# Group normalization and attention: the normalization's coefficients on VectorE instead of GpSimd

### What does this kernel compute?

```python
def group_norm(x, w, b):                      # x: (16, 512, 32, 32)
    xg = x.reshape(B, 32, 16, 32, 32)
    mean = xg.mean(axis=(2, 3, 4), keepdims=True)
    var = xg.var(axis=(2, 3, 4), keepdims=True)
    xn = ((xg - mean) * rsqrt(var + 1e-5)).reshape(B, 512, 32, 32)
    return xn * w + b

h = group_norm(x, gn_w, gn_b)
q, k, v = split(einsum('bchw,oc->bohw', h, qkv_w) + qkv_b, 3)
attn = softmax(einsum('bnc,bmc->bnm', q, k) / sqrt(512))
h = einsum('bnm,bmc->bnc', attn, v)
out = x + einsum('bchw,oc->bohw', h, proj_w) + proj_b
```

### Which lines change?

`norm_coefs` moves from GpSimd's list into VectorE's, in the setup and in every batch that has a next one. A Newton step is three operations there instead of four: it forms (rstd * vhalf * rstd - 1.5) * rstd, whose sign is turned back in `ha`. Twelve operations take the place of fifteen, and the constant tile `c15` goes. GpSimd keeps the reductions over partitions.

```diff
-    COEFS = 4 * NEWTON + 3
+    COEFS = 3 * NEWTON + 3
...
-        def norm_coefs(pool, b):
-            pool.wait_ge(stat, at(b, STATS, STATS))
+        def norm_coefs(dve, b):
+
+            dve.wait_ge(stat, at(b, STATS, STATS))
             k = 0
             for _ in range(NEWTON):
-                nc.gpsimd.tensor_tensor(newt[:, :], rstd[:, :], rstd[:, :], ALU.mult).then_inc(coef, 1)
...
+                wait(dve, coef, at(b, COEFS, k))
+                nc.vector.tensor_tensor(newt[:, :], rstd[:, :], vhalf, ALU.mult).then_inc(coef, 1)
+                dve.wait_ge(coef, at(b, COEFS, k + 1))
+                nc.vector.tensor_tensor(newt[:, :], newt[:, :], rstd[:, :], ALU.mult).then_inc(coef, 1)
+                dve.wait_ge(coef, at(b, COEFS, k + 2))
+                nc.vector.scalar_tensor_tensor(out=rstd[:, :], in0=newt[:, :], scalar=1.5, in1=rstd[:, :],
+                                               op0=ALU.subtract, op1=ALU.mult).then_inc(coef, 1)
+                k += 3
+            dve.wait_ge(coef, at(b, COEFS, k))
+            nc.vector.scalar_tensor_tensor(out=ha[:, :], in0=rstd[:, :], scalar=(-1.0) ** NEWTON, in1=gnw[:, :],
+                                           op0=ALU.mult, op1=ALU.mult).then_inc(coef, 1)
+            dve.wait_ge(coef, at(b, COEFS, k + 1))
+            nc.vector.tensor_tensor(hm[:, :], gmean, ha[:, :], ALU.mult).then_inc(coef, 1)
+            dve.wait_ge(coef, at(b, COEFS, k + 2))
+            nc.vector.tensor_tensor(hb[:, :], gnb[:, :], hm[:, :], ALU.subtract).then_inc(coef, 1)
...
         def pool_setup(pool):
-            nc.gpsimd.memset(c15[:, :], 1.5).then_inc(consts, 1)
...
-            norm_coefs(pool, 0)
...
         def dve_setup(dve):
             group_variances(dve, 0)
+            dve.wait_ge(small_in, 4 * 16)
+            norm_coefs(dve, 0)
             dve.wait_ge(vec_mm, 1)
             nc.vector.tensor_copy(gbias[:, :], ps[:, U_BANK, 0:CT]).then_inc(vec_out, 1)
...
         def dve_batch(dve, b, nxt, before):
             if nxt is not None:
                 group_variances(dve, nxt)
+                norm_coefs(dve, nxt)
             v_lo_half("c11", 2)
             v_lo_half("c11", 3)
             v_c22(1, 0)
...
         def pool_batch(pool, b, nxt, before):
             max_over_partitions(1)
-            if nxt is not None:
-                norm_coefs(pool, nxt)
             sum_over_partitions(0)
```

More of the change, by code:

```diff
@@ L158, in group_norm_attention @@
         dmean, dsq, dvar = (sb(n, [P, CT, SUBS]) for n in ("dmean", "dsq", "dvar"))
-        rstd, newt, c15 = (sb(n, [P, CT]) for n in ("rstd", "newt", "c15"))
+        rstd, newt = (sb(n, [P, CT]) for n in ("rstd", "newt"))
         ha, hm, hb = (sb(n, [P, CT]) for n in ("ha", "hm", "hb"))
@@ L281, in group_means @@
             if isinstance(b, int) and b == 0:
-                dve.wait_ge(consts, 2)
+                dve.wait_ge(consts, 1)
             dve.wait_ge(stat, at(b, STATS, k))
@@ L477, in pool_setup @@
                 weight_lo(pool, ws_lod_pool, 1, t)
-            norm_coefs(pool, 0)
-            pool.wait_ge(consts, 3)
+            pool.wait_ge(consts, 2)
             nc.gpsimd.partition_all_reduce(tot[:, 0, 0:P], ones[:, :], P, RMAX).then_inc(changed, 1)
```

### Where does the old version spend its time?

The page is one execution under the profiler, slowest core; times in us unless marked ns, Lnnn a source line. Parts: engine busy times, 40 slices in busy tenths (PEclk is TensorE's granted clock), DMA queues, the critical chain, the costliest instruction groups (busy, mean ns, idle before and its releaser), DMA issues.

```text
span 1982.0 us, 29119 instructions
## 1 busy us (share of the span) xinstructions
PE 1970.2 (99%) x9952; PEld 1686.0 (85%) x9952; DVE 1645.0 (83%) x2357; ACT 1001.7 (51%) x1522; POOL 288.0 (15%) x327
## 2 busy tenths in 40 slices
PE   8999999999999999999999999999999999999999
PEld 7888888888888888888888888888888888888887
DVE  7798897978879788796987979788797887979868
ACT  6564454644545545454554546445454454545542
POOL 2020110301102021020201103011020110202001
PEclk8999999999999999999999999999999999999999
DMA  5423425244152531425233252441524315252232
GB/s 202 182 106 120 148 74 198 83 143 159 32 201 80 181 120 56 177 85 201 95 106 132 101 180 96 136 152 50 201 79 159 142 35 198 84 200 97 80 112 75
DMA packets 74204, 250.61 MB, mean 126 GB/s; under 512 B 13184, under 2 KB 14208, under 8 KB 65984
## 3 DMA queue, kind: packets, MB, share of 16 engines
q1 hardware_dynamic: 73488, 248.40, 35.2%
q0 software_dynamic: 688, 1.85, 0.3%
HBM read 209.20 MB, written 40.96 MB: 126 GB/s over the span
## 4 chain that ended last, share of the span: by engine, by line
PE 95%; DVE 2%; DMA 1%; issue 0%; SPq 0%; ACT 0%; DVEq 0%; ACTq 0%
PE ps L384 32%; PE ps L385 32%; PE ps L386 32%; DMA pv_lo<-pv_keep 1%; DMA xs_b<-in_x 1%; DVE st L1038 0%; DVE acc L1049 0%; DMA pv_keep<-tot 0%; DVE bn L263 0%; DVE v_lo L1075 0%; DVE pt_lo L1056 0%; SPq L419 0%; DVE h_lo L342 0%; ACT h_hi L338 0%; PE ps L443 0%
## 5 line engine op out<-in xcount | busy, mean ns | idle before, releaser
L384 PE MATMUL ps<-pt_hi,v_hi 128*128 128x512 f32 x1024 | 399.2, 390 | 0.3 <-DVE pt_lo L1056 0.3
L385 PE MATMUL ps<-pt_lo,v_hi 128*128 128x512 f32 x1024 | 399.0, 390 | 0.0
L386 PE MATMUL ps<-pt_hi,v_lo 128*128 128x512 f32 x1024 | 398.9, 390 | 0.0
L386 PE MATMUL ps<-g_hi,h_lo 128*128 128x512 f32 x896 | 349.0, 390 | 0.0
L384 PE MATMUL ps<-g_hi,h_hi 128*128 128x512 f32 x896 | 349.0, 390 | 0.0
L385 PE MATMUL ps<-g_lo,h_hi 128*128 128x512 f32 x896 | 349.0, 389 | 0.0
L384 PE MATMUL ps<-pv_hi,h_hi 128*128 128x256 f32 x896 | 254.0, 283 | 0.0
L386 PE MATMUL ps<-pv_hi,h_lo 128*128 128x256 f32 x896 | 254.0, 284 | 0.0
L385 PE MATMUL ps<-pv_lo,h_hi 128*128 128x256 f32 x896 | 254.0, 283 | 0.0
L1235 POOL PARTITION_ALL_REDUCE tot<-acc x32 | 70.3, 2198 | 1107.8 <-DVE acc L1032 1107.8
L384 PEld LDWEIGHTS ps<-pt_hi,v_hi 128*128 128x128 f32 x1024 | 192.4, 188 | 40.1 <-DVE pt_lo L1056 0.7
(11 more groups left out here) (139 smaller groups left out, 3419.3 us busy)
## 6 DMA issues: line engine op xcount, KB each, us to landing
res<-in_x SPq DMA_DIRECT2D x31, 1024.0 KB, 5.0
pv_hi<-pv_keep SPq DMA_DIRECT2D x16, 1792.0 KB, 7.3
pv_lo<-pv_keep SPq DMA_DIRECT2D x16, 1792.0 KB, 11.2
wm_hi<-wm_keep SPq DMA_DIRECT2D x15, 1792.0 KB, 7.3
wm_lo<-wm_keep SPq DMA_DIRECT2D x15, 1792.0 KB, 11.1
xs_b<-in_x SPq DMA_DIRECT2D x17, 1024.0 KB, 5.0
xs_a<-in_x SPq DMA_DIRECT2D x16, 1024.0 KB, 4.7
ob<-in_x SPq DMA_DIRECT2D x15, 1024.0 KB, 6.9
```

What stands on the lines that cost most here:

```text
L384: nc.tensor.matmul(ps[:, bank, cs], lh, rh, start=first, stop=False, skip_group_check=seeded)
L385: nc.tensor.matmul(ps[:, bank, cs], lh, rl, start=False, stop=False, skip_group_check=seeded)
L386: return nc.tensor.matmul(ps[:, bank, cs], ll, rh, start=False, stop=last, skip_group_check=seeded)
```

### What were the times without the change?

| | |
|---|---|
| median of 3 runs | 1983.72 us (1983.49 to 1984.82) |
| the profiled execution's own time | 1983.81 us |
| its span in the profile | 1982.0 us |
| TensorE (PE) busy | 1970.2 us, 99% |
| VectorE (DVE) busy | 1645.0 us, 83% |
| ScalarE (ACT) busy | 1001.7 us, 51% |
| GpSimd (POOL) busy | 288.0 us, 15% |
| share of TensorE in the chain that ended last | 95% |
| granted clock, mean | 0.997 |

### What happened to the run time?

Change in run time: +3.0%.

The kernel takes 2043.24 us after the change (2043.05 to 2043.27, four runs) against 1983.76 us before: the ratio is 1.030, with a 95% interval of 1.029 to 1.031. It is 59.5 us slower. The forecast was 1997.0 us, with a range up to 2003.

What follows compares the result with a forecast made beforehand. The prediction took TensorE to bound the kernel, in a chain of waits from batch to batch. It summed 1983.7 + 11 (V in 15 batches) + 2.5 (setup) = 1997.3 us and predicted 1997.0 us, range 1990.0 to 2003.0.

Steps and rivals of the forecast that it cites:

- The direction: Whole kernel: slower after the change, at a chance of 0.88, against 0.03 for faster and 0.09 for no change.
- twelve dependent operations step by 0.21 to 0.22 us: VectorE, each batch: they push its program by about 2.5 us; TensorE waits about 0.74 us in V, 11 us over 15 batches.
- removes nothing from the path: GpSimd: its coefficients are ready long before ScalarE reads them, so taking them off, with the idle stretch, shortens nothing.
- VectorE falls behind by only 1.1 us: VectorE, each batch: its delay is only about 1.1 us, as it now skips short waits for TensorE.
- the outputs behind it seem to have that much room: Outputs stage, behind the values: it seems to have room for VectorE's delay of about 1.1 us.
- the setup loses 2.5 us: Setup: the block stands ahead of the copy of gbias, for which TensorE already waits, costing another 2.5 us.
- the clock as a further loss: Setup: perhaps more than 2.5 us is lost if the longer pause keeps TensorE at its lower clock.
- The rival named in the forecast: VectorE: steps under 0.15 us, or a sum otherwise in time, fit 1.76 us of room: 1986 us; no change had 0.09.

### Why was the prediction wrong?

The direction was right, and so was one of the three terms of the loss. The main cause of the measured 59.5 us is not the time of the added operations but what the move did to two other things. One is the time at which GpSimd's first sum over partitions runs: with that sum held back by a wait, and VectorE's loop moved, the kernel took 27.3 us less than with the loop moved alone. The other is the address of VectorE's loop: moving it by 64 instructions that do nothing gave back 19.0 us. The remaining 13.5 us (1996.93 against 1983.41) are VectorE's added work. Read from the stages of the batches, the three are 26.3 us (15 times 1.75 in G, the next image's first product), 20.9 us (13 times 1.33 in G and 15 times 0.24 in V, the values) and 12.3 us (15 times 0.82 in V). Differences of whole times also hold the setup, and it varies: the first image's V began at 98.95 to 103.53 us in the profiles.

- That twelve dependent operations step by 0.21 to 0.22 us and make TensorE wait 0.74 us a batch for the sum ahead of the last two products of V: the mechanism was right, and the size a little short. They step by 0.20 us; with both other terms taken away V takes 20.97 instead of 20.15 us, 0.82 us in 15 batches. In the changed kernel itself V lost 1.07 us, of which a quarter of a microsecond went when the loop was moved.
- That taking the operations off GpSimd, with the idle stretch before its sums, "removes nothing from the path" and so matters to nobody: this step failed, and it was the costliest. Behind its small operations GpSimd ran MODIFY_POOL_CONFIG, and its first sum over partitions started 5.64 us behind that, 15.9 us behind the first output matmul. Without them the sum starts at 10.3 us and runs beside the values' last two lower halves, which take 3.33 instead of 1.29 us together. Before, the same slowing (3.07 instead of 1.23 us) hit a lower half of the exponentials behind the shifts, the operations that subtract the maximum; there VectorE would otherwise have waited 2.07 us for ScalarE, so it cost nearly nothing. Ahead of the shifts it delays these, the exponentials and the normalization that wait for them, and VectorE pays the wait for ScalarE as well. The page "SBUF — State Buffer" of the Trainium skill, section "Who interferes with whom", says that a VectorE instruction with two SBUF inputs contends with a GpSimd instruction that reads SBUF, and that the order of issue decides which of the two blocks. The trace agrees in that one such operation loses about 2 us beside this sum in either kernel; that this contention is the reason was not tested apart.
- That VectorE falls behind by only 1.1 us and "the outputs behind it seem to have that much room": the outputs did, 43.55 us before and after. But the room that ran out was that of the next image's G, a stage that the forecast did not look at. VectorE's difference that ScalarE's last upper half waits for started 0.87 us ahead of G before (768.14 against 769.01) and 1.40 us behind it after (665.66 against 664.26). Only behind that upper half does ScalarE copy the start values of G's next sum, and TensorE waits 1.4 us for them.
- The length of VectorE's code was overlooked. Between two jumps of the loop the trace records 300 instructions of VectorE, its sequencer's included, instead of 275. At every jump VectorE then stands still for about 2 us, and 64 packets of some 8 KB more come in on the instruction queue, about five for each of 13 jumps. The kernel before, given 26 instructions ahead of its setup and 25 in its loop that do no work, shows the same pauses and takes 1992.68 us instead of 1983.08. The changed kernel with its loop moved by 64 instructions shows none and takes 2024.24 us. The page "Runtime: NRT & Kernel Launch" of the Trainium skill, section "Instruction fetch mechanics", has the rule: a taken branch to a place outside the window of loaded code makes the engine wait for a load. The trace agrees, with 1.94 us of idle time at the jump.
- That the setup loses 2.5 us: it does not. TensorE's wait for gbias did rise, from 0.6 to 2.8 us, and the first G began 1.16 us later (37.99 instead of 36.83). But that G took 24.55 instead of 25.99 us: from 40.3 to 43.0 us the granted clock was 0.51 in the profile before, the lower level of 1.2 GHz, and 1.00 after. The scores then began at 62.54 instead of 62.82 us, and V at 100.99 instead of 101.11. So the wait that was forecast is there, and its effect was lost in the setup; the forecast had feared the clock as a further loss. Why the clock stood higher was not tested.
- That the likeliest time was 1997.0 us: with the sum held back and the loop moved the kernel takes 1996.93 us, so the mechanism that was forecast is there and about as large as forecast. That the two numbers are so close is partly luck, as the forecast counted 11 us for V and 2.5 for the setup, and V alone cost 12.3. The range failed since nothing in it stood for a side effect on another engine or for the code.
- The rival named in the forecast, that the operations step by under 0.15 us and hide, did not come about: they step by 0.20 us.

### What carries over to other kernels?

Work that is taken off an engine that nobody waits for moves that engine's next operation, and that can land beside another engine's operation that it slows: ask what will now run earlier and what it will run next to, and look at the stage that follows, not only at the one that is changed. To see how much earlier, split the idle time ahead of that operation into the wait for its input and the engine's own: here the input came some 9 us into an idle stretch of 15 us. In a loop, compare an engine's instructions per pass and the packets on the instruction queue before and after; where an "issue" wait appears at the loop's jump, moving the loop's start by some instructions that do nothing shows whether the code's address is the cause. Passes that no jump precedes are a control that the trace holds already.

### What did the runs show of the hardware?

- A loop of 300 VectorE instructions paused about 2 us at each jump at one address, and not at all 64 instructions further on. With 275 instructions at the place of the kernel before there was no pause. Where exactly the limit lies was not tried.
- GpSimd's change from small operations to a sum over partitions cost 5.5 to 5.8 us in each of 15 batches of the kernel before, from MODIFY_POOL_CONFIG to the sum; most of the rest of the idle stretch ahead of the sum (226.4 us in 15 batches) was waiting for VectorE. In the two kernels where 15 small operations were put back, the change to them cost 6.6 to 7.5 us in all but the first batch, and the change from them 5.5 to 6.0 us. In the batches of kernels without the small operations, MODIFY_POOL_CONFIG is absent and the sum starts 0.2 us behind its input, unless it is held back by a wait.
- A first sum over partitions on GpSimd (3.5 to 4.7 us) made one operation of VectorE with two SBUF inputs beside it 1.8 to 2.0 us longer, and not each of them: in the kernel before, a running sum inside it (at 742.31) took its usual 0.69 us. Behind the shifts the slowed operation ended within 0.1 us of the sum: at 746.17 against 746.10 before, at 629.77 against 629.69 with the sum held back. It lost only about 0.6 us where the sum started while VectorE waited for ScalarE (1.88 instead of 1.23 us, with GpSimd's 15 operations put back).
